# Routed layer: queries and keys of two heads made as low and high halves in one unit, with another order of the routing

## The diff under test

The weights and biases of queries and keys are reordered on the host so that one unit holds the low halves (64 rows) of two heads and the high halves of the same two. A unit makes each half once, VectorE multiplies it with cosine and sine in one operation of 512 that reads the product twice, and GpSimd makes the turned low and high halves with a subtraction and an addition. Scores contract low and high halves apart, over 64 rows each, the two heads on different rows of the array; heads are grouped as g and g + 2 of each four. In the routing, E is made in ET's place, the score is a 257th column of the rows to be gathered, the gather of the rotary table goes to the head of `routed_ffn`, the transposes of E go in place behind the last four blocks of the MLP, the score rows are turned after the second and not the fourth head's products, and weight loads are issued between the spills. In the MLP, the addition of one and the last product go to GpSimd, the copy of `up` to ScalarE. The diff, cut to its core:

```diff
     inv = (np.float32(1.0) / np.float32(10000.0) ** (np.arange(0, HD1, 2, dtype=np.float32) / np.float32(HD1))).astype(np.float32)
     ang = (np.arange(T, dtype=np.float32)[:, None] * inv).astype(np.float64)
     cos, sin = np.cos(ang), np.sin(ang)
-    return np.concatenate([cos, cos, -sin, sin], 1).astype(np.float32)
+    return np.concatenate([cos, cos, sin, sin], 1).astype(np.float32)
 
 
...
 def route(nc, K, w):
 
 
...
         def _(sp):
             load_routed(sp, K, w, ROUTED_LOADS[:1])
 
-            hh = HD1 // 2
-            for r0, n, src in ((0, H1, w["bq"]), (H1, KV1, w["bk"])):
-                rows = src.rearrange("(h d) -> h d", d=HD1)
-                sp.dma_start(brow[r0:r0 + n, 0, :], rows).then_inc(s_brow, 16)
-                sp.dma_start(brow[r0:r0 + n, 1, 0:hh], rows[:, hh:HD1]).then_inc(s_brow, 16)
-                sp.dma_start(brow[r0:r0 + n, 1, hh:HD1], rows[:, 0:hh]).then_inc(s_brow, 16)
+            sp.dma_start(brow[:], w["bqk"]).then_inc(s_brow, 16)
             row = lambda a, n_: a.rearrange("(a n) -> a n", a=1).broadcast_to([P, n_])
             col = lambda a, m=0: a.rearrange("(p a) -> p a", a=1)[m * P:(m + 1) * P, :]
             wm = K.w_memory
                      (WoT, wm["WoT"].rearrange("(h p) c -> p h c", p=P)))
             for dst, src in loads:
                 sp.dma_start(dst, src).then_inc(s_mld, 16)
-            load_routed(sp, K, w, ROUTED_LOADS[1:9])
+            load_routed(sp, K, w, ROUTED_LOADS[1:4])
             for dst, n in ((K.g_state, "g_state"), (K.b_state, "b_state")):
                 for m in range(KC):
                     sp.dma_start(dst[:, m:m + 1], col(wm[n], m)).then_inc(K.s_state, 16)
...
                 for n in range(3):
                     sp.dma_start(K.made[n].rearrange("p (m h n) -> p m h n", m=2, h=H2)[:, :, h, :],
                                  made_of[:, h % 2, n, :].rearrange("p (m n) -> p m n", m=2)).then_inc(s_spill[h % 2], 16)
+                if h == 1:
+                    load_routed(sp, K, w, ROUTED_LOADS[4:7])
+                if h == 3:
+                    load_routed(sp, K, w, ROUTED_LOADS[7:9])
             sp.wait_ge(s_pr, 3 * H2)
             load_routed(sp, K, w, ROUTED_LOADS[9:])
...
 
                 if t >= 2:
                     dve.wait_ge(s_sc, t - 1)
-                dve.scalar_tensor_tensor(out=prod[:, t % 2, :], in0=HS[:, t, :], scalar=1.0, in1=K.w_router[:],
+                dve.scalar_tensor_tensor(out=prod[:, t % 2, :], in0=HS[:, t, 0:D], scalar=1.0, in1=K.w_router[:],
                                          op0=ALU.mult, op1=ALU.mult, accum_out=K.SCORE[:, t:t + 1]).then_inc(s_sc, 1)
             dve.wait_ge(s_sc, NT)
-            dve.tensor_copy(spread[:], K.SCORE[:].rearrange("p (t a) -> p t a", a=1).broadcast_to([P, NT, P])).then_inc(s_spr, 1)
...
             for b in range(B):
                 dve.wait_ge(s_g, b + 1)
                 dve.tensor_copy(K.XS[:, b, :], g_ps[:, b, 0:D + 1]).then_inc(s_gc, 1)
-            dve.wait_ge(s_g, 3)
-            dve.tensor_copy(K.ROPE[:], rope_ps[:]).then_inc(s_gc, 1)
 
         @block.scalar
         def _(act):
...
                     keys_values(h + 1)
                 product(h, 1)
                 product(h, 2)
-                if h == 3:
+                if h == 1:
                     pe.wait_ge(s_spr, 1)
                     for t in range(NT):
                         ins = pe.transpose(s_ps[:, t, :], spread[:, t, :], K.ident[:])
...
             pe.wait_ge(s_e, NT)
             for b in range(B):
                 for i in range(TB):
-                    pe.matmul(g_ps[:, b, 0:D], E[:, b * TB + i, :], HS[:, b * TB + i, :], start=(i == 0), stop=(i == TB - 1),
-                              skip_group_check=True)
-                for i in range(TB):
-                    ins = pe.matmul(g_ps[:, b, D:D + 1], E[:, b * TB + i, :], K.SCORE[:, b * TB + i:b * TB + i + 1],
-                                    start=(i == 0), stop=(i == TB - 1), skip_group_check=True)
+                    ins = pe.matmul(g_ps[:, b, 0:D + 1], E[:, b * TB + i, :], HS[:, b * TB + i, :], start=(i == 0),
+                                    stop=(i == TB - 1))
                 ins.then_inc(s_g, 1)
-            pe.wait_ge(K.s_loaded["rope_tab"], 16)
-            for k in range(2):
-                for b in range(B):
-                    for i in range(TB):
-                        ins = pe.matmul(rope_ps[:, k, b * P:(b + 1) * P], K.rope_tab[:, i, k * P:(k + 1) * P],
-                                        E[:, b * TB + i, :], start=(i == 0), stop=(i == TB - 1))
-            ins.then_inc(s_g, 1)
-
-            for q in range(4):
-                for t in range(4 * q, 4 * q + 4):
-                    ins = pe.transpose(et_ps[:, t, :], E[:, t, :], K.ident[:])
-                ins.then_inc(s_et, 1)
 
 
 def routed_ffn(nc, K):
...
         def _(pool):
             c = Count(pool, s_pool)
             rms_pool(pool, c, 0)
-            for u in range(NQ):
+            for u in range(PAIRS):
 
                 pool.wait_ge(s_t, 2 * u + 2)
-                pool.tensor_tensor(qkT[:, u, :], t1[:, u % 2, :], t2[:, u % 2, :], ALU.add).then_inc(s_rope, 1)
+                low, high = turned[:, u % 2, 0:2, :], turned[:, u % 2, 2:4, :]
+                pool.tensor_tensor(qkT[:, 2 * u, :], low[:, 0, :], high[:, 1, :], ALU.subtract).then_inc(s_rope, 1)
+                pool.tensor_tensor(qkT[:, 2 * u + 1, :], high[:, 0, :], low[:, 1, :], ALU.add).then_inc(s_rope, 1)
             for g in range(H1 // 2):
...
+            def one_more(u):
+                pool.wait_ge(s_eg, u + 1)
+                pool.tensor_scalar(e2[:, u % 2, :], e1[:, u % 2, :], 1.0, None, ALU.add).then_inc(s_one, 1)
+
+            one_more(0)
+            one_more(1)
+            for u in range(FF1 // P):
+                pool.wait_ge(s_gate, u + 1)
+                pool.wait_ge(s_up, u + 1)
+                pool.tensor_tensor(mT[:, u, :], e2[:, u % 2, :], sq[:, u % 2, :], ALU.mult).then_inc(s_m, 1)
+                if u + 2 < FF1 // P:
+                    pool.wait_ge(s_m, u + 1)
+                    one_more(u + 2)
+
         @block.vector
         def _(dve):
             dve.wait_ge(K.s_loaded["ln1"], 16)
             rms_vector(dve, XS, K.ln1, 0)
-            for u in range(NQ):
+            dve.wait_ge(s_rot, 1)
+            for u in range(PAIRS):
                 dve.wait_ge(s_qk, u + 1)
                 if u >= 2:
-                    dve.wait_ge(s_rope, u - 1)
-                for tt, c0, k, bias in ((t1, 0, 0, K.b_qk), (t2, S, 1, K.b_qk_sw)):
-                    dve.scalar_tensor_tensor(out=tt[:, u % 2, :], in0=big[:, u % 4, c0:c0 + S], scalar=bias[:, u:u + 1],
-                                             in1=ROPE[:, k, :], op0=ALU.add, op1=ALU.mult).then_inc(s_t, 1)
+                    dve.wait_ge(s_rope, 2 * (u - 1))
+                for half, bias in enumerate((K.b_lo, K.b_hi)):
+                    rows = big[:, u % 4, half * S:(half + 1) * S].rearrange("p (a s) -> p a s", a=1).broadcast_to([P, 2, S])
+                    dve.scalar_tensor_tensor(out=turned[:, u % 2, 2 * half:2 * half + 2, :], in0=rows, scalar=bias[:, u:u + 1],
+                                             in1=ROPE[:], op0=ALU.add, op1=ALU.mult).then_inc(s_t, 1)
             dve.wait_ge(K.s_loaded["b_v"], 16)
             for n in range(4):
                 b, c = divmod(n, 2)
...
             c = Count(dve, s_dv)
             for u in range(FF1 // P):
 
-                gate, up = big[:, u % 4, 0:S], big[:, u % 4, S:2 * S]
-                dve.wait_ge(s_eg, u + 1)
-                c.link(dve.tensor_scalar(e2[:, u % 2, :], e1[:, u % 2, :], 1.0, None, ALU.add))
+                gate = big[:, u % 4, 0:S]
+                dve.wait_ge(s_one, u + 1)
                 c.link(dve.reciprocal(e2[:, u % 2, :], e2[:, u % 2, :]))
-                c.link(dve.tensor_tensor(e2[:, u % 2, :], e2[:, u % 2, :], gate, ALU.mult))
-                dve.tensor_tensor(mT[:, u, :], e2[:, u % 2, :], up, ALU.mult).then_inc(s_m, 1)
+                dve.wait_ge(s_up, u + 1)
+                dve.tensor_tensor(e2[:, u % 2, :], e2[:, u % 2, :], gate, ALU.mult).then_inc(s_gate, 1)
 
             dve.wait_ge(s_eg, FF1 // P + 1)
             c.link(dve.tensor_scalar(gs1[:], gs[:], 1.0, None, ALU.add))
...
 
         @block.scalar
         def _(act):
+            act.wait_ge(s_tab, 1)
...
                 if u >= 2:
                     act.wait_ge(s_m, u - 1)
                 act.activation(e1[:, u % 2, :], big[:, u % 4, 0:S], ACT.Exp, scale=-1.0).then_inc(s_eg, 1)
+                act.activation(sq[:, u % 2, :], big[:, u % 4, S:2 * S], ACT.Copy).then_inc(s_up, 1)
...
+                if u >= 4:
+                    q = u - 4
+                    act.wait_ge(s_et, q + 1)
+                    act.activation(K.ET[:, 4 * q:4 * q + 4, :].rearrange("p t s -> p (t s)"), o_ps[:], ACT.Copy).then_inc(s_etc, 1)
             act.activation(gs[:], XS[:, :, D], ACT.Exp, scale=-1.0).then_inc(s_eg, 1)
```

(130 more changed lines are left out.)

## The program it belongs to

```python
scores = einsum('btd,d->bt', hidden, w_router)
_, idx = top_k(scores, 128); idx = sort(idx)     # 128 of 1024 rows of each of 2 batches
x = hidden[b, idx].reshape(256, 256)
h = rms_norm(x, ln1_w)
q = (h @ wq + bq).reshape(256, 16, 128)
kk = (h @ wk + bk).reshape(256, 8, 128)
v = (h @ wv + bv).reshape(256, 8, 128)
q = q * cos + rotate_half(q) * sin               # cos, sin of the row's position idx
kk = kk * cos + rotate_half(kk) * sin            # rotate_half(t) = [-t[64:], t[:64]]
att = softmax(causal(einsum('shd,thd->hst', q, repeat(kk, 2)) / sqrt(128)))
x1 = x + einsum('hst,thd->shd', att, repeat(v, 2)) @ wo
h2 = rms_norm(x1, ln2_w)
processed = x1 + silu(h2 @ w_gate) * (h2 @ w_up) @ w_down
gate = sigmoid(scores[b, idx])
output = hidden.at[b, idx].set(gate * processed + (1 - gate) * x)
```

## The kernel as it stood

| what | value |
|---|---|
| median of three runs | 1893.35 us (1891.57 to 1896.76) |
| profiled execution | 1897.89 us, span 1895.8 us |
| PE / DVE / ACT / POOL busy, whole span | 83% / 69% / 57% / 57% |
| count of greater scores on DVE, first start to the selection | 822.94 to 848.87 us |
| end of route's gather and turn to first work of routed_ffn on DVE | 877.40 to 880.45 us |
| queries and keys, first product to the values' first | 885.06 to 938.64 us |
| attention, time from one group of two heads to the next | 4.83 us, eight groups |
| MLP, DVE's four operations of a block of 128 | 2.90 us, of them the reciprocal 1.75 us |

### Profiler output for the unedited kernel

One profiled execution on the slowest core, in us unless ns is written; L12 is line 12 of the kernel. 1 busy time (PEld: TensorE's weight loads), 2 busy tenths in 40 slices (PEclk: granted clock), 3 DMA queues, 4 the chain that ended last, 5 costly groups with the idle time before them and its releaser, 6 DMA issues. The chain is left out here.

```text
span 1895.8 us, 30332 instructions
## 1 busy us (share of the span) xinstructions
PE 1575.7 (83%) x8692; PEld 1041.7 (55%) x8692; DVE 1311.7 (69%) x3488; ACT 1084.2 (57%) x2339; POOL 1084.6 (57%) x1256
## 2 busy tenths in 40 slices
PE   4669999999999855358987389999999999989798
PEld 2413333333333314236565378888888888878566
DVE  4467777777777603561435589999999999994342
ACT  1105666666666641120040269999999999997241
POOL 5301465564554663100220469999999999985253
PEclk9858999999999977678998699999999999999899
DMA  3311001001010001660101000000000010000000
GB/s 119 124 34 32 22 19 34 17 24 28 18 31 21 2 1 45 230 205 10 51 39 45 1 1 1 1 1 1 1 1 1 1 45 1 1 1 1 1 23 23
DMA packets 39284, 59.53 MB, mean 31 GB/s; under 512 B 8808, under 2 KB 33280, under 8 KB 38272
## 3 DMA queue, kind: packets, MB, share of 16 engines
q1 hardware_dynamic: 39168, 58.14, 9.4%
HBM read 40.94 MB, written 16.78 MB: 30 GB/s over the span
## 5 line engine op out<-in xcount | busy, mean ns | idle before, releaser
L1877 POOL TENSOR_SCALAR c_R<-c_Z,c_negtau 128x256 f32<-128x256 f32 x519 | 589.1, 1172 | 50.7 <-DVE c_negtau L1946 29.0
L588 ACT ACTIVATE a_PT<-a_sc 128x512 f32<-128x512 f32 x576 | 316.2, 601 | 260.7 <-PE a_sc L653 258.2
L493 DVE TENSOR_REDUCE a_mpart<-a_nat 128x1 f32<-128x512 f32 (+3 forms) x640 | 378.0, 632 | 124.7 <-PE a_nat L620 78.6
L1832 ACT ACTIVATE c_R<-c_Z,c_negtau 128x256 f32<-128x256 f32 x1017 | 425.9, 517 | 3.3 <-DVE c_negtau L1946 1.7
L1913 DVE BATCH_NORM_STATS2 c_stat<-c_R 128x6 f32<-128x512 f32 x576 | 380.7, 678 | 1.3 <-ACT c_R L1832 1.3
L617 PE MATMUL a_nat<-KS,QS 96*128 96x512 bf16 (+3 forms) x768 | 253.6, 348 | 68.5 <-DVE a_mpart L493 35.9
L460 POOL TENSOR_SCALAR_AFFINE_SELECT a_PT<-a_PT 128x512 f32<-128x512 f32 x128 | 79.2, 638 | 267.1 <-ACT a_PT L588 267.1
L1749 PE MATMUL c_z<-mem,c_R 128*128 128x256 f32 x1024 | 231.5, 379 | 0.0
L653 PE MATMUL a_sc<-QS,KS 128*128 128x512 bf16 (+3 forms) x768 | 218.4, 330 | 3.1 <-ACT a_PT L588 2.3
L1749 PEld LDWEIGHTS c_z<-mem,c_R 128*128 128x128 f32 x1024 | 192.9, 190 | 25.4
L617 PEld LDWEIGHTS a_nat<-KS,QS 96*128 96x128 bf16 x768 | 74.5, 98 | 202.4 <-DVE a_mpart L493 162.5
(11 more groups left out here) (329 smaller groups left out, 2302.2 us busy)
## 6 DMA issues: line engine op xcount, KB each, us to landing
qk_parts<-a_parts SPq DMA_DIRECT2D x4, 1536.0 KB, 5.9
QS<-qk_parts SPq DMA_DIRECT2D x192, 32.0 KB
KS<-qk_parts SPq DMA_DIRECT2D x192, 32.0 KB
made<-m_made SPq DMA_DIRECT2D x24, 256.0 KB, 2.8
mem<-made SPq DMA_DIRECT2D x3, 2048.0 KB, 7.8
X<-in_L_attn_x_dram SPq DMA_DIRECT2D x1, 2048.0 KB, 8.4
ternary<-a_W_T SPq DMA_DIRECT2D x1, 2048.0 KB, 6.3
mem<-in_L_ffn_wq_dram SPq DMA_DIRECT2D x1, 2048.0 KB, 14.4
```

Of the source, the lines that this page charges most:

```text
L493: dve.tensor_reduce(mpart[:, b, j:j + cnt, i, k0 // 512], src, AX.X, ALU.max).then_inc(s_max, 1)
L588: act.activation(PT[:, n % 3, c, :], sc[:, u % 3, :], ACT.Exp, scale=SCALE0).then_inc(s_exp, 1)
L1832: act.activation(split(i, h) if r < NR else whole(i, h), Z[:, slot(i), h, :], ACT.Relu, bias=threshold(i, r, h)).then_inc(s_ra[r], 1)
L1877: pool.tensor_scalar(split(i, h) if r < NR else whole(i, h), Z[:, slot(i), h, :], threshold(i, r, h), 0.0, ALU.add, ALU.max).then_inc(s_rp ...
```

## Forecast, written ahead of the run

Engines take turns in the routed layer, so nearly every microsecond of its chain counts: 13 + 3.5 + 5 + 27.5 - 3 + 3.5 + 1 = 50.5 us gone, about 1843 us, 1826 to 1862 in 8 of 10 cases.

## Measured

The edit saved 2.8% of the run time.

| | before | after |
|---|---|---|
| median | 1894.81 us (1891.57 to 1896.76, four runs) | 1841.68 us (1839.34 to 1843.29, four runs) |
| ratio | | 0.972, 95% interval 0.9701 to 0.974 |
| profiled execution's span | 1895.8 us | 1841.0 us |

The account below looks back on a forecast made before the run.

Parts of the forecast that it names:

- Queries and keys: Query and key products: twelve units of four full products, at most 2.06 us each, about 26 us in place of 53.6; 27.5 gone.
- slow first products: Start of the query and key products: the first ones run slow, included in the stretch's about 26 us.
- Earlier ranks: Routing: count ends near 830, the eight heads' products then set the ranks' start at 836, not 849.45; 13 us gone.
- fewer small loads at the front: Front of the routed layer: fewer small loads there save 1 us.
- Gather, rotary product and transposes: Routing: one-column products go, 3.5 us; rotary product moves to the norm and selection transposes into the MLP, together about 5 us.
- Scores over half the rows: Attention scores: twice the products over half the rows, mostly overlapping on separate array halves; costs 3 us.
- that case: Attention scores: none of the half products overlap and run one after another, costing up to 12 us.
- MLP: MLP: DVE chain falls from 2.90 us a block by 0.7 us, handing over to POOL gives part back; 3.5 us gone.

## Review

### Why the prediction was right, step by step, and where it was not

The prediction was 1843 us; 1841.68 was measured. **The main cause is the stretch of queries and keys, which fell from 53.6 to 22.5 us because the swapped product is no longer made.** That is 31.1 of the 55.2 us that the touched stretches lost; the routing, the move of the rotary product and the MLP gave the rest, and the scores took 2.8 us back. With the old units and the old scores put back alone the kernel took 1866.66 us, 25.0 more.

- **Queries and keys: forecast -27.5, measured -31.1 us.** Both kernels make 48 full products there. The old one makes beside them, for each of 24 heads, the same product with swapped halves: four half-width products in 1.02 us, and the two full ones next to them take 1.06 us, where two full ones by themselves take 0.86. TensorE set the old pace too: it ran without a gap at 2.08 us a unit, while VectorE (DVE) was idle 1.21 us and GpSimd (POOL) 1.35 us of it. The swap is now a matter of which half GpSimd subtracts. The new unit of two heads was expected to cost at most 2.06 us and costs 1.73, as successive pairs of full products overlap by 0.17 us; that is the mis-sized term, 4.0 us over twelve units. The forecast's 26 us for the stretch also held slow first products, which did not come: it starts at a mean granted clock of 1.00, with the rotary product, the gather of the rotary table, just ahead of it. With that product back in the routing the stretch took 25.5 us and not 22.5, and the old units behind the rotary product took 51.0 us and not 53.6. So about 3 of the 31.1 us hang on what runs ahead. That DVE and POOL do not set the pace was right: each has 0.3 us left in a unit.
- **Earlier ranks (TensorE's first work with the selection): forecast -14 (of it 1 for fewer small loads at the front), measured -15.0 us.** The reasoning was that the count of greater scores on DVE would start near 804, once the score rows are turned after the second head, and that the products of the memory attention's eight heads, held up by their spills to DRAM, would then end last. It started at 799.8 and was over at 826.2, and the ranks started at 831.6 behind the products. The small loads counted for more than the 1 us given them: the first of the heads' products came 2.1 us sooner after the router weight's issue. Either half of the change gives most of the 15 us: with only the score rows turned late again the ranks came 5.0 us later, with only the weight loads in front of the spills again 5.8 us. Traces with the same code up to the ranks differ by up to 2.6 us there, so these sizes are rough. In the first of the two kernels the ranks waited 3.34 us for DVE, in the second they stood behind the heads' products: the start of the ranks is the later end of two chains, so the halves cannot be added. The kernel with both put back was not run.
- **Gather, rotary product and transposes: forecast -8.5, measured -5.7 us; this step missed its size.** The gather with the score as a 257th column was forecast at -3.5 and gave -3.0. The moves of the rotary product (the gather of the rotary table) and of the transposes were forecast at -5 and gave -2.7: the rotary product was taken at its old 7.39 us, and behind the idle time at the change of functions it ran at a mean granted clock of 0.70 and took 10.32 us. With it back in the routing it took 7.31 us, but TensorE was then idle for 6.46 us, the query products started at a mean clock of 0.52, and the kernel took 1842.16 us. So this move gave 0.5 us by the medians and 1.9 to 3.5 us by the traces.
- **Scores over half the rows: forecast +3, measured +2.8 us.** The forecast took most of the doubled products to overlap, since the two heads use separate rows of the array. They do: with both heads' products read from the same rows, which leaves out the second head's own scores, the kernel took 1848.04 us, 6.4 more, and from the values to the output product the trace has 11.9 us more than before the change. The forecast had put that case at 12 us. The Trainium skill, page "TensorE: Matmul & The Clock Gate", section "Part 3: Packing small matmuls — row/col tiling", says that matmuls on different tiles of the array run at the same time. The Trainium skill, page "TensorE: Matmul & The Clock Gate", section "Why this matters for your kernels", says that a single matmul over 32 rows takes as long as one over 128. The traces agree with the first, and over 64 rows with the second: four products of 256 columns over 64 rows take 1.07 us with two of them on other rows and 1.92 us without, or 0.48 each, and one over 128 rows takes 0.48.
- **MLP: forecast -3.5, measured -6.1 us; this term was too small.** DVE's pace went from 2.90 to 2.25 us a block (seven blocks: 4.5 us less), nearly the whole of the two operations moved. The start, the last handover and the change of functions behind it took about 1 us of it back. What was not foreseen is the end: the last 18 records of the down product went from 6.88 to 4.15 us, at a mean granted clock of 1.00 in place of 0.60. TensorE had less idle time ahead of them, with a pace of 2.25 us and the moved transposes in its gaps; which of the two lifted the clock was not tried. Nor was the MLP put back by itself in any run, so its part rests on the two traces alone.

The misses went both ways: queries and keys, ranks and MLP gave 7.2 us more than forecast, the move of the rotary product 2.8 less. The sum of the touched stretches is -55.2 against a forecast of -50.5, and the median fell by 53.1. That 1843 came within 1.4 us of the result is in part luck: the misses offset each other, and the forecast was taken from 1893.35 us, while the median of the four runs before is 1894.81.

### What to carry to other kernels

When a rotation needs a product and its swapped copy, arrange the weights so that the two halves come out side by side and let the elementwise engine pick: half the product work goes, and the price, contractions over 64 rows, stays small (2.8 us here) as long as the pair of them stands on different rows (11.9 us where they did not). In a part where engines take turns, price a moved product at the clock that it will meet, and its successor too: moving it can change both by 3 us. And where two chains of work meet, undoing one of two remedies shows only by how much that chain then ends behind the other, not what both remedies give together.

### What the runs showed of the hardware that was not expected

- Overlap did not need the products of different rows to alternate: low and high half of one head and then of the other took the same 1.07 us as the alternating order. How the engine arranges this was not looked into.
- The same 64 records of the rotary product took 10.32 us in the changed kernel, and 7.38 us in the two kernels whose ranks came 5.0 and 5.8 us later (score rows turned late, and loads in front of the spills). In the three other kernels that run it at this place they took 9.01, 10.00 and 10.03 us. In all of them the gather of the rows ran ahead and TensorE had then been idle 3.38 us. The view by windows of the changed kernel, gather and then rotary product, and under it that of the kernel with the loads in front (columns as us, busy us and records by engine, mean granted clock, DMA share, GB/s):

```profile
836.40:846.60 10.20, 10.19 (x32) 8.09 (x32) 0.43 (x1) 0.00 (x0) 0.00 (x0) 0.70 0.85 301
850.00:860.30 10.30, 10.30 (x66) 10.30 (x67) 1.66 (x6) 0.00 (x0) 0.89 (x2) 0.70 0.00 0
```

```profile
840.10:849.60 9.50, 9.40 (x32) 7.51 (x32) 0.43 (x3) 0.00 (x0) 0.00 (x0) 0.76 0.84 312
853.00:860.30 7.30, 7.30 (x66) 7.30 (x67) 1.61 (x6) 0.00 (x0) 0.89 (x2) 1.00 0.00 0
```

A mean of 0.70 is a mixture of the two levels, 1.2 and 2.4 GHz, and 1.00 is the upper one throughout. What decided between them, after the same work and the same idle time, stays open. The product at 7.38 us and the shorter gather took back 3.7 of the 5.8 us by which the ranks came later with the loads in front; the other 2.1 us are within what the runs differ by, and at 1842.02 us that kernel was not slower.
